# A mixture-of-experts kernel: the up products of the last tiles made as two products of 64 rows each

**Profile.** The page is one execution under the profiler, slowest core; times in us unless marked ns, Lnnn a source line. Parts: engine busy times, 40 slices in busy tenths (PEclk is TensorE's granted clock), DMA queues, the critical chain, the costliest instruction groups (busy, mean ns, idle before and its releaser), DMA issues.

```text
span 307.5 us, 9793 instructions
## 1 busy us (share of the span) xinstructions
PE 284.7 (93%) x3525; PEld 258.4 (84%) x3526; DVE 199.3 (65%) x327; ACT 150.0 (49%) x230; POOL 174.8 (57%) x157
## 2 busy tenths in 40 slices
PE   7799999878889999999999999999999999999950
PEld 5566779757779999999999999999999999999930
DVE  0537887974788678677686786767768555455520
ACT  3447875003566556555564655655655333343220
POOL 5600112137008878876776776767778888876232
PEclk9857999969999999999999999999999999999996
DMA  5999999985402232332323223233223232243231
GB/s 163 371 381 410 424 424 420 423 361 202 157 2 53 39 55 54 38 66 37 60 46 51 53 35 53 52 45 59 35 39 65 35 54 54 39 67 43 29 34 17
DMA packets 15839, 38.80 MB, mean 126 GB/s; under 512 B 4034, under 2 KB 10306, under 8 KB 13602
## 3 DMA queue, kind: packets, MB, share of 16 engines
q0 software_dynamic: 10016, 14.59, 25.4%
q1 hardware_dynamic: 4946, 23.73, 19.3%
q10 hardware_dynamic: 848, 0.13, 0.2%
HBM read 31.16 MB, written 9.50 MB: 132 GB/s over the span
## 4 chain that ended last, share of the span: by engine, by line
PE 76%; DMA 7%; DVE 7%; issue 4%; ACT 2%; SPq 1%; POOL 1%; DVEq 0%; ACTq 0%; POOLq 0%
PE banks L763 32%; PE bank L779 29%; DMA out_rows<-row_region,scatter_idx 5%; PE banks L615 3%; PE bank L743 3%; PE bank L632 2%; PE bank L608 2%; DMA store<-in_x 2%; PE bank L642 1%; PE banks L624 1%; PE banks L600 1%; PE banks L650 1%; DVE cond_region L962 1%; SPq L359 1%; POOL out_rows L456 1%
## 5 line engine op out<-in xcount | busy, mean ns | idle before, releaser
L763 PE MATMUL banks<-xs_region,store 128*128 128x128 f16 x1872 | 111.0, 219 | 0.7 <-DVE store L1017 0.7
L779 PE MATMUL bank<-store 128*128 x936 | 108.6, 273 | 3.0 <-DVE row_region L1039 1.6
L763 PEld LDWEIGHTS banks<-xs_region,store 128*128 x1872 | 107.6, 98 | 2.1 <-issue 1.2
L779 PEld LDWEIGHTS bank<-store 128*128 128x128 f16 x936 | 89.7, 98 | 13.7 <-issue 3.5
L456 POOL DMA_INDIRECT out_rows<-row_region,scatter_idx x39 | 75.3, 1931 | 24.0 <-issue 14.2
L1028 DVE SCALAR_TENSOR_TENSOR row_region<-banks,undo_up,b1s_sb 128x1024 f32<-128x1024 f32 x39 | 50.0, 1283 | 51.8 <-PE banks L763 51.8
L444 POOL DMA_INDIRECT xs_region<-xn_dram,gather_idx x39 | 38.4, 985 | 41.6 <-ACT row_region L569 34.8
L561 ACT ACTIVATE store<-row_region 128x1024 f16<-128x1024 f32 x39 | 41.2, 1057 | 30.0 <-DVE row_region L1028 30.0
L1033 DVE SCALAR_TENSOR_TENSOR store<-row_region,store 128x1024 f16<-128x1024 f32 x39 | 47.8, 1226 | 12.3 <-ACT store L561 12.3
L449 POOL DMA_INDIRECT xs_region<-gates_dram,gather_idx x39 | 45.8, 1174 | 12.5 <-issue 11.6
L555 ACT COPY xs_region<-bank 128x512 f16<-128x512 f16 x39 | 22.8, 585 | 52.6 <-PE bank L743 52.5
(11 more groups left out here) (141 smaller groups left out, 189.3 us busy)
## 6 DMA issues: line engine op xcount, KB each, us to landing
store<-in_w SPq DMA_DIRECT2D x16, 1024.0 KB, 24.1
store<-in_x SPq DMA_DIRECT2D x8, 256.0 KB, 13.0
cond_region<-in_c_norm POOLq DMA_DIRECT2D x8, 256.0 KB, 9.0
xn_dram<-xs_region POOLq DMA_DIRECT2D x8, 256.0 KB, 7.0
cond_region<-in_c_w SPq DMA_DIRECT2D x8, 192.5 KB, 11.5
cond_region<-in_b SPq DMA_DIRECT2D x1, 1024.0 KB, 20.9
xs_region<-xn_dram,gather_idx POOLq DMA_INDIRECT x39, 2.8
xs_region<-gates_dram,gather_idx POOLq DMA_INDIRECT x39, 2.7
```

The costliest lines, as they stand in the source:

```text
L763: mm = pe.matmul(ps_h[slot][:, c], weights(pair[w], w, column(c, k), P), xgt[:, slot, a, k], start=j == 0, stop=j == len(terms) - 1)
L779: mm = pe.matmul(ps_y[slot], ht[:, slot, a, c], weights(pair[w], w, W1N + c * D, D), start=c == 0 and a == HI and w == HIGH_AT, stop=c == ...
```

**Old kernel.**

| what | value |
|---|---|
| time, median of 2 runs | 309.58 us (309.37 to 309.79) |
| the profiled execution: time / span | 309.14 us / 307.5 us |
| TensorE busy, products / weight loads | 284.7 us (93%) / 258.4 us (84%) |
| VectorE / ScalarE / GpSimd busy | 199.3 (65%) / 150.0 (49%) / 174.8 us (57%) |
| granted TensorE clock, mean of the core | 0.959 |
| line 763, the up product: count, mean of one | 1,872, 219 ns |
| line 779, the down product: count, mean of one | 936, 273 ns |

**Computes.**

```python
logits = flat_x @ W_router + b_router
top_vals, top_idx = jax.lax.top_k(logits, 2)
router_weights = softmax(logits kept only at top_idx)
for e in range(8):
    h = relu(flat_x @ W1[e] + b1[e])          # 256 -> 1024
    y = h @ W2[e] + b2[e]                     # 1024 -> 256
    w = router_weights[:, e] * any(top_idx == e)
    final_output += y * w[:, None]
x = x + final_output
```

**Change tried.** In `up` for the last tiles (`in_halves=not split`), each chunk column is made for rows 0 to 63 and then for rows 64 to 127, all six terms for one half and then all six for the other. Each of these products has 64 moving rows instead of 128, and each comes with its own load of the 128x128 weights. The addresses are computed as often as before. The calls with `split=False` are those for t = 28 to 36, which make the up product of tile t+2, that is of tiles 30 to 38.

```diff
+            halves_of = (slice(0, P // 2), slice(P // 2, P))
+
-            def up(pair, t, slot, low_pieces=None):
+            def up(pair, t, slot, low_pieces=None, in_halves=False):
...
-                        for j, (w, k, a) in enumerate(terms):
-                            mm = pe.matmul(ps_h[slot][:, c], weights(pair[w], w, column(c, k), P),
-                                           xgt[:, slot, a, k], start=j == 0, stop=j == len(terms) - 1)
+                        for rows in halves_of if in_halves else (slice(0, P),):
+                            for j, (w, k, a) in enumerate(terms):
+                                mm = pe.matmul(ps_h[slot][:, c, rows], weights(pair[w], w, column(c, k), P),
+                                               xgt[:, slot, a, k, rows], start=j == 0, stop=j == len(terms) - 1)
                     mm.then_inc(h_mm, 1)
...
-                    up(weights_of(n % 2), t + 2, n % 2, low_pieces=i * PIECES + PIECES + 2 if n == 2 and split else None)
+                    up(weights_of(n % 2), t + 2, n % 2, low_pieces=i * PIECES + PIECES + 2 if n == 2 and split else None,
+                       in_halves=not split)
```

**Estimate beforehand.** TensorE, without idle time among the last tiles, was taken as the bound: six of nine longer up stages add 0.7 us and hitches 0.3 us to 309.58 us, giving 310.6 us, range 309.7 to 315.0.

**Outcome.** Slower: a run takes 5.3% more time than it did.

| what | before | after |
|---|---|---|
| time, median of 2 runs | 309.58 us (309.37 to 309.79) | 324.76 us (324.59 to 324.93) |
| ratio, 95% interval | | 1.0532 [1.0458, 1.0605] |
| the profiled execution: time / span | 309.14 / 307.5 us | 324.93 / 323.3 us |
| granted TensorE clock, mean | 0.959 | 0.911 |
| start of the product at line 685, behind the router | 54.81 us | 69.87 us |

Measured, the changed kernel is 5.3% slower. Executions of one and the same kernel differ here by up to 6%, as the experiments show, and the ratios leave out those over 1.5% above the fastest of their kernel, so that they are not the quotients of the medians.

What follows compares the result with a forecast made beforehand.

Steps and rivals of the forecast that it cites:

- What bounds the kernel where the change acts: Last tiles: TensorE has no idle time; the chain of waits runs through its blocks alone, a period of 5.52 us.
- One product of 64 rows at 29.1 ns, a stage +0.11 us: Up stages of tiles 30 to 38: 26.7 + 2.4 = 29.1 ns per product; 96 make 2.79 us, +0.11 us.
- small products near the router: Products of 136 down to 8 columns at full clock: the seven of 64 to 16 columns took 27 ns each.
- Hitches of 0.3 us where twice the instructions are issued beside the address arithmetic: Halved up stages: 0.3 us added for hitches where the doubled instructions are issued beside the address arithmetic.
- The last three of the nine stages hide behind the scatters: Kernel's end, from release of tile 34's rows: a chain of scatters; only six stages count in full, +0.7 of +1.0 us.
- slow weight loads: Halved up stages: loads at register addresses take 40 ns a pair, 318.6 us; slower by over 2% was given 0.19.

**Why the prediction was wrong: the head of the kernel was taken as fixed.**

**What happened.** The measured 15.2 us (309.58 to 324.76 us) are not a cost of the halved products. The main cause is TensorE's clock in the first 65 us, which comes out anew in each execution: in the profiled execution of the changed kernel it stood at 1.2 GHz from about 20 to 64 us, in that of the kernel before only from about 13 to 26 us, and the work behind the router began at 69.87 us and not at 54.81. Both executions of the first measurement of the changed kernel were of the long kind, which is luck as far as the runs show. Run again, the unedited changed kernel took 307.22 to 318.21 us (median 309.16 us, 11 executions), while the kernel before took 306.36 to 324.16 us (median 310.77 us, 25). With 48 products whose results are overwritten put ahead of three of the waits for `x`, TensorE no longer waited there, its clock held at 2.4 GHz up to the router in both profiled executions, and the kernels took 308.55 us with halves and 307.99 us without.

**What bounds the kernel where the change acts: right.** Among the last tiles TensorE has no idle time (in the kernel before it was busy for 10.00 of every 10 us from 210 to 290 us), and the longer up stages stand in the chain of waits at full size.

**One product of 64 rows at 29.1 ns, a stage +0.11 us: right.** It measured 2.80 us / 96 = 29.2 ns, +0.12 us. The estimate came from small products near the router with static addresses; loads of differing weights at register addresses keep the same pace. The Trainium skill, "TensorE: Matmul & The Clock Gate", section "Wait — 56ns, not 53.3ns?", states a fixed cost of about 2.5 ns a product at full clock and a floor of about 25 ns from start to start. An estimate from that cost, 26.7 + 2.5 = 29.2 ns, agrees with the 29.2 ns of this trace.

**Hitches of 0.3 us where twice the instructions are issued beside the address arithmetic: wrong in place and in size.** Inside the halved stages there is no gap. There are two hitches, 0.46 us where the loop goes round and 0.23 us where it ends, 0.69 us together; the kernel before has neither, and what makes them isn't shown.

**The last three of the nine stages hide behind the scatters: right in kind, not settled in size.** With the clock held in the head, TensorE's time from the first up product to the last down product grew by 1.74 us and the median time by 0.56 us; 0.7 us for six stages and 0.3 us for hitches were forecast. The executions of one kernel still spread over 2.5 to 4.2 us there, so that 0.56 us has no firm sign.

**The step that failed.** The sum was made on top of 309.58 us as if the rest of the program would run as in the one trace at hand: a change in the head was put at nothing, without a reason, and the range of 309.7 to 315.0 us held room only for the nine stages. In its place the runs showed a head that varies by itself: the product behind the router started at 52.7, 54.81, 62.6 and 69.87 us in four traces with the same code up to there, and the 15.06 us between the two of the first measurement are nearly all of the 15.8 us by which the span grew. The trace of before already showed the sign: its clock was at half for 13 us in the head, behind a wait of 1.61 us for `x`, while the DMA engines were busy throughout (a share of about 1.0, some 400 GB/s). Which block comes late differs: the third in the trace of before, the fourth in that of after, with the fall behind it each time. The rival that the prediction named, slow weight loads (318.6 us), is not what made the kernel slower, though its time was nearer to the measured one.

**What stays open.** Why the clock came back after 13 us in one execution and after 44 in another, with TensorE busy throughout in the latter, isn't explained by these runs. The length of the wait doesn't settle it: with halves in the last tile alone, a wait of 2.11 us was followed by 3.4 us at half clock, and in the two traces of the changed kernel waits of 2.25 and 2.43 us by 27 and 44 us. Nor is it shown why both executions of the first measurement fell the same way. Later the same program stayed at or below 318.21 us in 11 executions, while with halves in the last tile alone two of four took 325.79 and 326.0 us; that the programs or the measurements differ in how often the long kind comes is not excluded.

**What to carry to other kernels.**

When two kernels differ by several per cent, compare first where each stands at a landmark ahead of the change, and the granted clock up to there; here 15.06 of 15.8 us were gone before the first changed instruction. If the clock falls in a stage in which TensorE waits for loads, the kernel's time can be a draw, as it was here. Before a change worth a fraction of a per cent is judged, take many executions, or fill that wait with products whose results are overwritten, in both kernels, which cut the spread of the kernel before from 17.8 to 4.2 us. Splitting a product's moving rows from 128 to 64 costs little on TensorE here, where nothing waits for the half: 4.5% of the stage, and two hitches of 0.69 us together.

**What the runs showed of the hardware.**

- At half clock TensorE was busy in every window from 20 to 64 us of the kernel after and the clock still stayed at 1.2 GHz; in the kernel before it rose after 7 us of unbroken work of the same stages (from 19 to 26 us), when the changed kernel was run again after 27 us (at 46 us), and with halves in the last tile alone after 3.4 us (at 23.7 us). The Trainium skill, "TensorE: Matmul & The Clock Gate", section "What's actually happening", states that the clock is gated by how busy TensorE has been, and that the number of slow products at the start differs from run to run. The falls behind the waits for `x` agree with the first; the late rises, with TensorE's rows busy without a pause, do not, and the measurement decides. As to the second, these traces differ not at the start (the clock is 1.00 up to 12 us in all of them) but in a later stretch, and the time of the kernel before spreads over 17.8 us.
- Executions of one program on one chip ran from 306.36 to 324.16 us, in step with the mean clock: 0.975 and 0.912 at the two ends.
- A weight load of 128x128 float16 keeps pace with a product every 29.2 ns, at addresses from registers, over 96 pairs in a row.
- The loop with the doubled products loses 0.46 to 0.50 us at its way back, in all three traces with nine halved stages; the loop of the kernel before shows no gap there.
